# A four-layer graph network on one core: a new work order between layers 1 and 2, weights and inputs of layers 3 and 4 loaded ahead, and layer 3's value mixing in split parts

## What was changed

It has three parts. The lists between layers 1 and 2 are new: the eight gelu operations of a graph stand closer together on ScalarE, among other moves. Buffers that outlive a phase (`Shared`, `Late`) let layer 2 load and split layer 3's four weight matrices and load its first two graphs, and let layer 3 do the same for layer 4; the loading blocks at the phases' start are gone, and the waits for the last stores move to where a buffer is first written again. In layer 3 the probabilities and values are kept as high and low parts, and each mixing matmul becomes three fp32r passes; this adds a low-part subtraction on VectorE for each of four copies of probabilities (`copylo`), the value copy becomes two operations (`vhi` on ScalarE, `vlo` on VectorE), and layer 3's lists are new.

```diff
-        copy.16@16 exp.18@16 exp.19@16 gelu.0@15 exp.20@16 gelu.1@15 copy.18@16 exp.21@16 exp.22@16 gelu.2@15
-        raw.0@16 exp.23@16 gelu.3@15 copy.20@16 copy.21@16 exp.24@16 exp.25@16 gelu.4@15 exp.26@16 gelu.5@15
-        copy.23@16 exp.27@16 gelu.6@15 exp.28@16 fhia.0@17 gelu.7@15 fhia.1@17 copy.25@16 qhi.0@17 qhi.1@17
...
+        fhib.1@15 exp.18@16 copy.16@16 exp.19@16 copy.18@16 exp.20@16 exp.21@16 exp.22@16 gelu.0@15 freshhi.3@16
+        gelu.1@15 raw.0@16 gelu.2@15 gelu.3@15 gelu.4@15 gelu.5@15 copy.20@16 gelu.6@15 gelu.7@15 fhia.0@17
+        copy.21@16 exp.23@16 fhia.1@17 exp.24@16 exp.25@16 exp.26@16 copy.23@16 qhi.0@17 qhi.1@17 exp.27@16
...
 ORDERS_2 = {
     "pe": """
-        score.2+3 score.3+3 turn.0+3 query.1+2 mix.3+4 turnx.0+1 mix.0+3 turnx.1+1 value.0+2 turn.1+3 value.1+2
-        mix.1+3 turn.2+3 score.0+2 mix.2+3 turn.3+3 turnout.0+4 query.0+1 score.1+2 turnout.1+4
+        score.0+3 turn.3+4 mix.2+4 score.1+3 mix.3+4 score.2+3 turn.0+3 score.3+3 query.1+2 turn.1+3 mix.0+3
+        turnx.0+1 turnout.0+4 turnx.1+1 turnout.1+4 value.0+2 turn.2+3 value.1+2 mix.1+3 query.0+1
     """,
     "act": """
-        featshi.0+1 exp.3+3 copy.1+3 featshi.1+1 copy.2+3 qhi.0+1 copy.3+3 exp.0+2 out.0+4 exp.1+2 out.1+4
-        exp.2+2 copy.0+2 qhi.1+1
+        vhi.1+3 qhi.0+2 copyhi.3+4 exp.0+3 copyhi.0+3 exp.1+3 exp.2+3 exp.3+3 qhi.1+2 copyhi.1+3 featshi.0+1
+        out.0+4 featshi.1+1 vhi.0+2 copyhi.2+3 out.1+4
     """,
     "dve": """
-        vcopy.1+3 row.0+3 row.1+3 x1.2+4 row.2+3 qlo.0+2 row.3+3 qlo.1+2 inv.0+3 x1.3+4 x1.0+3 vcopy.0+2
-        stats.0+4 featslo.0+1 featslo.1+1 x1.1+3 norm.0+4
+        inv.0+4 qlo.1+3 copylo.1+4 featslo.0+2 featslo.1+2 x1.0+4 copylo.2+4 vlo.0+3 vlo.1+3 x1.1+4 copylo.3+4
+        x1.2+4 row.0+3 row.1+3 qlo.0+2 x1.3+4 stats.0+4 row.2+3 copylo.0+3 row.3+3 norm.0+4
     """,
     "pool": """
         res.0 rstd.0+1
     """,
     "sp": """
-        loadx.0 loadbias.0+1 store.0+4
+        store.0+4 loadbias.0+2 loadx.0
     """,
...
+        self.gelu = ph.buf("gelu", [P, 4, N])
+        self.ident, self.power = ph.buf("ident", [P, P]), ph.buf("power", [P, NT])
+        self.edges = [self.adj[:, 2 * s:2 * s + 2].bitcast(BF16).rearrange("p a n -> p (a n)")
+                      .rearrange("p (t n) -> p t n", n=N) for s in range(STREAMS)]
+        self.x = [self.norm[:], self.gelu[:, 2:4].rearrange("p a n -> p (a n)").rearrange("p (t d) -> p t d", d=D)]
+
+        self.fresh = [self.adj[:, n].bitcast(F32).rearrange("p (c m) -> p c m", m=D) for n in range(4)]
+        self.halves = [[w[:].rearrange("p c m -> p (c m)")[:, n * CT * D:(n + 1) * CT * D]
+                        .rearrange("p (c m) -> p c m", m=D) for w in self.w1] for n in range(4)]
+        self.fresh_loaded = [ph.sem(f"fresh_loaded{n}") for n in range(4)]
+        self.fresh_hi, self.fresh_lo = ph.sem("fresh_hi"), ph.sem("fresh_lo")
+        self.x_loaded = Steps(ph.sems("x_loaded"), 16, 0, graphs)
...
                         sp.dma_start(rows(mid[g] if g < graphs else out[g - graphs]), xres[g % STREAMS][:]).then_inc(stored.of(g), 16)
-                for g in range(2 * graphs - STREAMS, 2 * graphs):
-                    stored.wait(sp, g, 16)
+                    if (k, g) == ("loadbias", graphs + 4):
+
+                        sp.wait_ge(fresh_lo, 4)
+                        for n in range(4):
+                            sp.dma_start(shared.fresh[n], w_third[n].rearrange("(t p) m -> p t m", p=P))\
+                                .then_inc(shared.fresh_loaded[n], 16)
+                    if (k, g) == ("loadbias", graphs + 14):
+                        sp.wait_ge(shared.fresh_lo, 4)
+                        for n in range(STREAMS):
+                            stored.wait(sp, graphs + n, 16)
+                            sp.dma_start(shared.x[n], rows(out[n])).then_inc(shared.x_loaded.of(n), 16)
+                            sp.dma_start(shared.edges[n], rows(no_edge[n])).then_inc(shared.bias_loaded.of(n), 16)
 
...
+                    if k == "raw" and i and graphs + 6 <= g < graphs + 10:
+                        n = g - graphs - 6
+                        act.wait_ge(shared.fresh_loaded[n], 16)
+                        act.activation(shared.halves[n][0], shared.fresh[n], ACT.Copy).then_inc(shared.fresh_hi, 1)
 
...
+                    if k == "norm2" and graphs + 6 <= g < graphs + 10:
+                        n = g - graphs - 6
+                        dve.wait_ge(shared.fresh_hi, n + 1)
+                        dve.tensor_tensor(shared.halves[n][1], shared.fresh[n], shared.halves[n][0].bitcast(F32),
+                                          ALU.subtract).then_inc(shared.fresh_lo, 1)
...
+        self.ident_b = ph.buf("ident_b", [P, P], BF16)
+        self.adj, self.hid_in = ph.bufs("adj", [P, NT, N], I32), ph.bufs("hid_in", [P, CT, N])
+
+        flat = [self.adj[s][:].bitcast(F32).rearrange("p t n -> p (t n)") for s in range(STREAMS)]
+        flat.append(self.hid_in[0][:].rearrange("p c n -> p (c n)"))
...
+        value = ph.bufs("value", [P, 2, NT, D], F32R)
         prob = ph.bufs("prob", [P, NT, N])
-        probT = ph.bufs("probT", [P, NT, N])
-        hid_t = ph.bufs("hid_t", [P, CT, N])
+        probT = ph.bufs("probT", [P, 2, NT, N], F32R)
+
+        norm = [prob[s][:, 0:2].rearrange("p a n -> p (a n)").rearrange("p (t d) -> p t d", d=D) for s in range(STREAMS)]
+        hid_t = [xres[s][:].rearrange("p t d -> p (t d)").rearrange("p (c n) -> p c n", n=N) for s in range(STREAMS)]
         low, total = ph.bufs("low", [P, NT]), ph.bufs("total", [P, NT])
...
-        load_weights(nc, ph, [(w[k], *split[k]) for k in raw_names],
-                     [(w["bo"].partition_broadcast(P), bo[:]), (w["ln_g"], ln_g[:]), (w["ln_b"], ln_b[:])],
-                     [prob[s][:].rearrange("p t n -> p (t n)") for s in range(STREAMS)], power, ident)
+        vectors_loaded = ph.sem("vectors_loaded")
...
+                        shared.stored.wait(sp, graphs + g, 16)
...
-                for g in range(graphs - STREAMS, graphs):
-                    stored.wait(sp, g, 16)
+                    if k == "loadx" and 3 <= g < 10:
+                        n = g - 3
+                        sp.dma_start(late.fresh[n], w_late[late.names[n]].rearrange("(t p) m -> p t m", p=P))\
+                            .then_inc(late.loaded[n], 16)
+                    if (k, g) == ("loadx", 10):
+                        for key, to in [("bd", late.bd), ("ln_g", late.ln_g), ("ln_b", late.ln_b)]:
+                            sp.dma_start(to[:], w_late[key].partition_broadcast(P)).then_inc(late.vectors_loaded, 16)
+                        for key in late.gates:
+                            sp.dma_start(late.gate_bias[key][:], w_late["b" + key]).then_inc(late.vectors_loaded, 16)
+                    if (k, g) == ("loadx", 14):
+                        sp.wait_ge(late.lo, len(late.names))
+                        for n in range(STREAMS):
+                            stored.wait(sp, n, 16)
+                            sp.dma_start(late.adj[n][:], rows(adj[n])).then_inc(late.adj_loaded.of(n), 16)
+                            sp.dma_start(late.hid_in[n][:], out_t[n].rearrange("(c p) n -> p c n", p=P))\
+                                .then_inc(late.hid_loaded.of(n), 16)
...
+                for f, (_, left, right) in enumerate(pairs):
+                    (lh, ll), (rh, rl) = shared.halves[left], shared.halves[right]
+                    for b in range(CT):
+                        for c in range(CT):
+                            mm = product(pe, bank[f][:, 2 + b, 0:D], (lh[:, c, b * P:(b + 1) * P], ll[:, c, b * P:(b + 1) * P]),
+                                         (rh[:, c], rl[:, c]), c == 0, c == CT - 1)
+                        mm.then_inc(multiplied, 1)
...
-                        copied.wait(pe, g, i + 1)
-                        v_ready.wait(pe, g, 2)
+                        copied_hi.wait(pe, g, i + 1)
+                        copied_lo.wait(pe, g, i + 1)
+                        v_hi.wait(pe, g, 2)
+                        v_lo.wait(pe, g, 2)
...
-                            mm = pe.matmul(bank[s][:, 3, 0:D], probT[s][:, b, i * P:(i + 1) * P], value[s][:, b],
-                                           start=b == 0, stop=b == NT - 1)
+                            mm = product(pe, bank[s][:, 3, 0:D],
+                                         (probT[s][:, 0, b, i * P:(i + 1) * P], probT[s][:, 1, b, i * P:(i + 1) * P]),
+                                         (value[s][:, 0, b], value[s][:, 1, b]), b == 0, b == NT - 1)
                         mm.then_inc(mixed.of(g), 1)
...
                                        accum_out=total[s][:, i:i + 1]).then_inc(probs.of(g), 1)
-                    elif k == "copy":
...
-                        act.activation(probT[s][:, :, i * P:(i + 1) * P],
-                                       bank[s][:, 2].rearrange("p (k q) -> p k q", q=P), ACT.Copy).then_inc(copied.of(g), 1)
```

(141 more changed lines are left out.)

288 lines of the change are left out of this document (120 added, 168 removed).

## What the kernel has to compute

```python
def layer1(x): x1 = x + attention(ln(x), 8 heads) @ wo + bo; return x1 + gelu(ln(x1) @ w1 + b1) @ w2 + b2
def layer2(x): return ln(attention(x, 8 heads) @ Wo + bo + x)

def layer3(x, adj):                                  # x: (16, 512, 256) float32
    Q, K, V = x @ Wq, x @ Wk, x @ Wv
    sc = where(adj == 0, -inf, einsum('bld,bmd->blm', Q, K) * scale)
    w = softmax(sc)
    out = einsum('blm,bmd->bld', w, V)               # the mixing of values
    return layer_norm(x + out @ Wo + bo, gamma, beta)

def layer4(adj, hid):
    mask = (adj[None] == labels)                     # four edge labels
    agg = einsum('dbmn,bnh->bmdh', mask / (count + EPS), hid)
    out = relu(linear(agg, Wd))
    r, z = sigmoid(linear(out, Wri) + linear(hid, Wrh)), sigmoid(linear(out, Wzi) + linear(hid, Wzh))
    n = tanh(linear(out, Wni) + r * linear(hid, Wnh))
    return layer_norm((1 - z) * n + z * hid)
```

## The kernel as it stood

| | before |
|---|---|
| median of three runs | 3136.2 us |
| the profiled execution: time, span | 3134.77 us, 3132.7 us |
| TensorE (PE) busy | 2941.0 us (94%) |
| VectorE (DVE) busy | 2273.6 us (73%) |
| ScalarE (ACT) busy | 1886.8 us (60%) |
| function-table loads of ScalarE from 1160 to 1260 us (8 at L951, 8 at L900) | 16 of 1283 ns each |
| 128x512 subtraction for a low part on DVE (L1618) | 684 ns each |

### Profiler output for the unedited kernel

The page is one execution under the profiler, slowest core; times in us unless marked ns, Lnnn a source line. Parts: engine busy times, 40 slices in busy tenths (PEclk is TensorE's granted clock), DMA queues, the critical chain, the costliest instruction groups (busy, mean ns, idle before and its releaser), DMA issues. The chain is left out here.

```text
span 3132.7 us, 68679 instructions
## 1 busy us (share of the span) xinstructions
PE 2941.0 (94%) x25104; PEld 2534.0 (81%) x25104; DVE 2273.6 (73%) x5399; ACT 1886.8 (60%) x3967; POOL 409.0 (13%) x414
## 2 busy tenths in 40 slices
PE   4899999999999997999999995999959999999997
PEld 4788888888888876888888884888848888888886
DVE  3888888888888864899999995555546667666674
ACT  3777777777777877899999994334422222222221
POOL 0111111211111110000000001011110111011010
PEclk8999999999999998999999997999979999999998
DMA  4433444333444432455555452112230110110110
GB/s 124 102 89 91 117 112 113 98 89 89 110 121 106 116 75 61 118 132 138 127 131 139 126 133 66 55 62 80 74 121 9 46 55 28 55 55 28 55 34 14
DMA packets 194391, 273.58 MB, mean 87 GB/s; under 512 B 22928, under 2 KB 103440, under 8 KB 194064
## 3 DMA queue, kind: packets, MB, share of 16 engines
q1 hardware_dynamic: 194064, 269.20, 32.0%
HBM read 92.95 MB, written 41.94 MB: 43 GB/s over the span
## 5 line engine op out<-in xcount | busy, mean ns | idle before, releaser
L1015 DVE CUSTOM_DVE_ANT_0 l_prob<-l_score_bank,l_bias 128x512 f32<-128x512 f32 x1024 | 687.1, 685 | 111.3 <-PE l_score_bank L804 51.7
L900 ACT ACTIVATE l_prob<-l_prob,l_low 128x512 f32<-128x512 f32 x1024 | 730.7, 717 | 54.2 <-DVE l_low L1015 53.0
L811 PE MATMUL l_turn_bank<-l_ident,l_prob 128*128 128x128 f32 x4096 | 607.0, 276 | 18.7 <-ACT l_probT L906 7.6
L811 PEld LDWEIGHTS l_turn_bank<-l_ident,l_prob 128*128 128x128 f32 x4096 | 480.5, 141 | 116.7 <-issue 31.9
L804 PE MATMUL l_score_bank<-l_stack 128*128 128x512 f32 x1024 | 429.9, 452 | 16.0 <-DMA l_stack<-l_parts 11.1
L906 ACT ACTIVATE l_probT<-l_turn_bank 128x512 f32<-128x512 f32 x640 | 377.0, 593 | 91.9 <-PE l_turn_bank L811 88.9
L1023 DVE COPY l_probT<-l_turn_bank 128x512 f32<-128x512 f32 x384 | 262.5, 684 | 50.4 <-PE l_turn_bank L811 50.2
L824 PE MATMUL l_mix_bank<-l_probT,l_value 128*32 128x128 f32 x8192 | 277.3, 276 | 2.6 <-ACT l_probT L906 2.6
L824 PEld LDWEIGHTS l_mix_bank<-l_probT,l_value 128*32 128x32 f32 x8192 | 208.5, 110 | 56.0 <-issue 49.1
L1524 PE MATMUL l_bank<-l_mapped_hi,l_mask 128*128 128x258 f32 x1024 | 239.8, 284 | 11.1 <-DVE l_mapped_lo L1618 6.4
L804 PEld LDWEIGHTS l_score_bank<-l_stack 128*128 128x128 f32 x1024 | 183.4, 191 | 47.1 <-issue 21.3
(11 more groups left out here) (284 smaller groups left out, 6901.4 us busy)
## 6 DMA issues: line engine op xcount, KB each, us to landing
l_stack<-l_parts SPq DMA_DIRECT2D x1024, 128.0 KB, 2.4
l_adj<-adj SPq DMA_DIRECT2D x32, 1024.0 KB, 6.4
l_x_sb<-x SPq DMA_DIRECT2D x48, 512.0 KB, 4.0
x<-l_xres SPq DMA_DIRECT2D x32, 512.0 KB, 3.0
l_bias<-no_edge SPq DMA_DIRECT2D x32, 512.0 KB, 4.9
no_edge<-l_edge SPq DMA_DIRECT2D x16, 512.0 KB, 7.5
x_t<-l_hid_t SPq DMA_DIRECT2D x16, 512.0 KB, 2.8
l_hid_in<-x_t SPq DMA_DIRECT2D x16, 512.0 KB, 7.2
```

The costliest lines, as they stand in the source:

```text
L811: mm = pe.transpose(turn_bank[:, n % 2, b * P:(b + 1) * P], prob[:, n % 4, b * P:(b + 1) * P], ident[:])
L900: act.activation(prob[:, n % 4], prob[:, n % 4], ACT.Exp, bias=low[s][:, column(i):column(i) + 1], scale=-1.0, accum_out=total[s][:, colum ...
L1015: dve.tensor_tensor_reduce(prob[:, n % 4], score_bank[:, n % SCORES], edges(g)[:, q], -HEAD_SCALE, 3e38, ALU.add, ALU.min, low[s][:, colum ...
```

## Timing with the edit

New time over old: 0.9699, so faster.

| | before | changed |
|---|---|---|
| median of four runs | 3135.19 us | 3041.74 us (3039.02 to 3042.67) |
| ratio, 95% interval | | 0.9699 (0.9682 to 0.9715) |
| the profiled execution: time, span | 3134.77, 3132.7 us | 3039.02, 3035.7 us |
| PE busy | 2941.0 us (94%) | 2904.2 us (96%) |
| DVE busy | 2273.6 us (73%) | 2319.5 us (76%) |

A forecast was written before the change was run, and what follows sets the result against it. TensorE was taken to bound layers 1 to 3, with gains at its idle seams and in layer 3's shorter work: 12 + 17 + 27 + 16 - 4 = 68 us, so 3068 us, between 3050 and 3095.

The forecast's parts named there:

- Between layers 1 and 2: Hand-over from layer 1 to 2: keeping gelu together on ScalarE returns 12 of 15 idle us of TensorE.
- Between layers 2 and 3: Seam of layers 2 and 3: weights already split and first features already there save 17 us at the most.
- Both halves of the forecast: Seam of layers 2 and 3: folding matmuls start 11 us sooner; idle time behind the fold shrinks by up to 7 us.
- Between layers 3 and 4: Seam of layers 3 and 4: of 31.8 us TensorE idle, 27 us go; last output, barrier and adjacency cast remain.
- Layer 3: Layer 3's 64 mixings: twelve fp32r passes take 1.41 us instead of 1.73; 20 us less 4, so 16 us.
- The 4 us deducted for switches between number formats: Layer 3: additional switches between number formats take 4 us of the 20 us that shorter mixings gain.
- Waits from the loads ahead: Layers 2 and 3: added low parts on VectorE and prefetched splits cost perhaps 4 us of waits.
- The way to the other side: Layer 3: TensorE waits out low parts, turning 16 us gain into 65 loss; 3183 us, chance of slower 0.04.

## Afterwards

### Why the time fell by more than forecast

The forecast was right that the kernel gets faster and in which places, and wrong in the size: it said 68 us and 3068 us, in a range from 3050 to 3095; measured were 93.5 us and 3041.74 us. The main cause of the measured gain is the new order between layers 1 and 2, worth 37.9 us between the two traces (575.2 to 537.3 us from the store of graph 13, in layer 1, to that of graph 24, in layer 2); with the old lists put back into the changed kernel it took 3084.8 us, 43 more. The other large parts are layer 3, 21.9 us, the seam between layers 3 and 4, 24.9 us, and that between layers 2 and 3, 16.7 us.

**Between layers 1 and 2: 12 us forecast, 37.9 measured. This is the step that failed.** That ScalarE, switching between the tables of gelu and exp, holds up the others was seen. The price was taken from the wrong place: TensorE's idle time in the 40 us where it is easiest to see (15 us, as it worked for 25.3), of which 12 were to come back. Two things were left out. The hand-over is longer than those 40 us: from the store of graph 13 to that of graph 24 TensorE was idle for 30.6 us before and for 7.1 in the changed kernel, 23.5 us less. And the clock was put at nothing: the same TensorE work took 544.7 us before and takes 530.2, 14.4 us less, at a mean granted clock of 0.98 before (0.79 in those 40 us) and 1.00 now; that the clock alone makes these 14.4 us is not shown. Together the two are the 37.9 us. The table loads, counted over the whole hand-over, would have come nearer: 24 of them at 1.283 us are 30.8 us of ScalarE, and 4 remain, so 25.7 us fall away. Of the 28.4 us by which the differences between the traces (96.4 us) exceed the forecast, 25.9 arise here.

The runs show how much of it the table loads are. Added to the new lists, with nothing moved, 20 loads cost 24.1 us (1.20 each), 20.2 of them (1.01 each) before the store of graph 17. Taken from the old lists, with gelu of the last two graphs left out and the order untouched, 24 loads gave back 23.7 us (0.99 each). The two kernels differ by 20 loads here, which makes 20 to 24 of the 37.9 us; the other 14 to 18 us are left for the order of the other work. Which of the moved items bring it stays open. That the order matters is also suggested by the run that only put the eight gelus of one graph side by side in the old lists: 14 loads less gave back 7.5 us, where 1.0 to 1.2 us each would have been 14 to 17.

The page "ScalarE: Activation LUTs" of the Trainium skill, section "What ACT_TABLE_LOAD costs", gives 1283 ns for such a load, and the trace agrees (1283 ns each). It adds a drain of about 1380 ns, 2.66 us for each switch; here the activation starts 1.29 us after the load does, and the 20 added loads cost 1.20 us each in the whole stretch, so the measurement, which decides here, is below half of that. The same page of the Trainium skill advises, in "Rules for kernel authors", to do all of one table set before switching; the new lists follow that, with 4 loads in place of 24.

**Between layers 2 and 3: 17 us forecast, 16.7 measured.** From the end of layer 2's last normalisation to the first query it took 26.3 us before and takes 9.6. Both halves of the forecast were right: an earlier fold of the weights (PE's idle time before it fell from 18.1 to 8.1 us), and first transposes that no longer wait for their input (5.2 us before). Ahead of it, the last piece of layer 2 became 3.1 us shorter, which was not forecast.

**Between layers 3 and 4: 27 us forecast, 24.9 measured.** TensorE's idle time fell from 31.8 to 7.0 us. What is left is what was named, last output, barrier and cast, and 3.2 us of other VectorE work that runs ahead of the cast.

**Layer 3: 16 us forecast, 21.9 measured.** A mixing of probabilities with values went from 1.73 to 1.42 us, as forecast (1.41). The 4 us deducted for switches between number formats are a second term that missed; no run shows such a cost. The graphs follow each other at 20.34 us in place of 21.60 (20.2 us over 16 graphs), which is the four mixings (4 x 0.31 = 1.24 us) with nothing lost. With float32 mixing put back and the new lists kept it was 21.54 us, so the passes did it. The low parts on VectorE cost TensorE nothing in the middle of layer 3: DVE was busy 54% of the time there before (108.4 us of 200) and is at 73% now (131.4 of 180), with TensorE busy 180.0 us of 180.

**Waits from the loads ahead: 4 us forecast for all of them, 8.1 measured in one place.** This term was too small. The loads of layer 3's first two graphs, four transfers of 512 KB, were issued ahead of the stack transfers, which bring the operands of the scores that TensorE was about to make in layer 2. Those came late, PE worked 0.61 us in 5 and restarted at the lower clock (0.50), and the distance between two stores was 52.1 us in place of 44.0. Issued behind the stack transfers they left it at 44.5; 3.1 us of that gain were lost again in the last piece of layer 2, half of them in its last projection, which then ran at a clock of 0.57. In the changed kernel it ran at 1.00, and the stretch around it in the kernel before (1914 to 1922 us) at 0.79: that this piece became 3.1 us shorter was luck. The trace suggests the same on a smaller scale where layer 3's four weight matrices are loaded, between the stores of graphs 17 and 18: TensorE waits 1.6 us for a stack transfer, and the distance is 46.9 us in place of 44.8. No run moved these loads, so this is not shown.

**The way to the other side** supposed that TensorE would wait for each low part. In the middle of layer 3 it did not: PE was busy for 180.0 of 180 us there.

### What to carry to other kernels

Where one engine holds up a hand-over, read the busiest engine's idle time and clock from a mark ahead of the disturbance to a mark in the next stage's steady state; its idle time in the worst window was only a part of the loss here (15 of 37.9 us). Count table loads in a stretch before looking at anything finer: each one cost 1.0 to 1.2 us of its 1.28 here. A load made ahead belongs behind the transfers that the running stage is about to wait for, and a float32 product whose operands can be split cheaply on an idle engine is shorter in three fp32r passes (1.42 against 1.73 us for four 128x256 products).

### What the runs showed of the hardware

Four 128x256 float32 products took 1.73 us, 0.43 each, and an fp32r pass 0.118 us: one product is as long as 3.7 passes, so three passes save only 18%. A copy on ScalarE needed no table load between two gelus: in the changed kernel one starts at 1176.54 us, 0.59 us after the gelu before it, and the next gelu at 1177.31. And the stall of some 5 us at 1760 us was not over when the data arrived: behind it PE ran at a granted clock of 0.50 for the next 5 us.
